# Row parameters spread over the partitions by GpSimd instead of by the load

### What does this kernel compute?

```python
def reference(x, ...):                        # x: (32, 250, 128)
    # token: binarised convolution of 3 taps, then batch norm
    y = conv(sign(x), sign(kernel)) + bias    # (32, 248, 64)
    h = (y - moving_mean) * rsqrt(moving_var + 1e-3) + beta
    # attention on the normalised rows, biased by relative position
    q, k, v = split(layernorm(layernorm(h), ln1_g, ln1_b) @ qkv_w + qkv_b)
    attn = softmax(q @ k.T + rel_bias) * scale
    h = h + layernorm((attn @ v) @ proj_w + proj_b, ln2_g, ln2_b)
    # feed-forward: top 2 of 8 experts, weighted by a softmax over the two
    z = layernorm(h)
    s = z @ Wg.T + bg                         # gate scores
    combine = sum over top 2 of softmax(top 2 of s) * one_hot(index)
    return h + sum_e combine[e] * (relu(z @ W1[e].T + b1[e]) @ W2[e].T + b2[e])
```

### What was edited?

The row parameters are loaded once, into one partition of a new tile `row_one`, at the same place in SyncE's queue. GpSimd, after the batch norm's power and before the first `power` and `residual`, waits for that load and copies the row to all 128 partitions of `rowp` with its partition_broadcast instruction. The semaphore `s_row` is now raised by that instruction, by 1, and the three waits on it are changed to match.

```diff
@@ -100,6 +100,7 @@
         qkv_sb = chan[:, A_QKV:A_PROJ]
         proj_sb = chan[0:C, A_PROJ:A_BN]
         bn_bias, bn_beta, bn_mean, bn_var = (chan[:, A_BN + i:A_BN + i + 1] for i in range(4))
+        row_one = sb("row_one", [1, R_ALL])
         rowp = sb("rowp", [128, R_ALL])
         proj_bias = rowp[:, R_PB:R_G]
         ln2g = rowp[:, R_G:R_B]
@@ -181,7 +182,8 @@
         s_x = [sem(f"x_loaded{b}") for b in range(NB)]
         s_chan = sem("channel_parameters_loaded")
         s_part = sem("partition_parameters_loaded")
-        s_row = sem("row_parameters_loaded")
+        s_one = sem("row_parameters_loaded")
+        s_row = sem("row_parameters_spread")
         s_hank = [sem(f"hankel_loaded{i}") for i in range(2)]
         s_w1 = [sem(f"w1_loaded{i}") for i in range(W1_LOADS)]
         s_w2 = sem("w2_loaded")
@@ -286,7 +288,7 @@
             load_x(0)
             load_x(1)
             load_x(2)
-            sp.dma_start(rowp[:], by_row_in.partition_broadcast(128)).then_inc(s_row, 16)
+            sp.dma_start(row_one[:], by_row_in.unsqueeze(0)).then_inc(s_one, 16)
             load_x(3)
             for i, (lo, hi) in enumerate([(0, HANKEL_ROWS), (HANKEL_ROWS, T)]):
                 first = table_rev[TABLE - 1 - 2 * MID + lo:TABLE - 2 * MID + lo]
@@ -646,7 +648,7 @@
             def residual(b):
 
                 wait_drained(pool, f"conv{b}")
-                pool.wait_ge(s_row, 16)
+                pool.wait_ge(s_row, 1)
                 nc.gpsimd.tensor_tensor(hb[b][:], h[b][:], by_row(ln2b, NJ), ALU.add).then_inc(s_hb, 1)
 
             def add_products(i):
@@ -670,10 +672,14 @@
                 nc.gpsimd.tensor_tensor(total[b][:], acc[2 * s + 1][:, cols], prod[PAIRS * s + PAIRS - 1][:, cols], ALU.add
                                  ).then_inc(s_total[b], 1)
 
+            def spread_rows():
+                pool.wait_ge(s_one, 16)
+                nc.gpsimd.partition_broadcast(rowp[:], row_one[:], channels=128).then_inc(s_row, 1)
+
             nc.gpsimd.memset(ones[:], 1.0)
             nc.gpsimd.memset(half[:], -0.5).then_inc(s_const, 1)
             pool.wait_ge(s_const, 1)
-            bn_powers(); power(LN_IN, 0); residual(0); power(LN_IN, 1); residual(1); residual(2); power(LN_IN, 2)
+            bn_powers(); spread_rows(); power(LN_IN, 0); residual(0); power(LN_IN, 1); residual(1); residual(2); power(LN_IN, 2)
             residual(3); power(LN_IN, 3); power(LN_ATTN, 0); power(LN_FFN, 0); power(LN_ATTN, 1); power(LN_ATTN, 2)
             power(LN_FFN, 1); power(LN_ATTN, 3); power(LN_FFN, 2); power(LN_FFN, 3); add_last(1); add_last(2)
 
@@ -813,7 +819,7 @@
 
             def centre_bias():
 
-                dve.wait_ge(s_row, 16)
+                dve.wait_ge(s_row, 1)
                 nc.vector.bn_stats(bias6[:], proj_bias).then_inc(s_bias, 1)
                 dve.wait_ge(s_bias, 1)
                 nc.vector.bn_aggr(bias_mv[:], bias6[:]).then_inc(s_bias, 1)
```

### What does the profiler show before the change?

The page is one execution under the profiler, slowest core; times in us unless marked ns, Lnnn a source line. Parts: engine busy times, 40 slices in busy tenths (PEclk is TensorE's granted clock), DMA queues, the critical chain, the costliest instruction groups (busy, mean ns, idle before and its releaser), DMA issues.

```text
span 64.1 us, 1459 instructions; the slowest of 8 cores (61.9 to 64.1 us)
## 1 busy us (share of the span) xinstructions
PE 55.9 (87%) x431; PEld 37.1 (58%) x431; DVE 47.0 (73%) x228; ACT 31.4 (49%) x101; POOL 12.9 (20%) x25
## 2 busy tenths in 40 slices
PE   5997999699999989999999999995999999997000
PEld 3776787567688769966554666441643554756000
DVE  0068788949376998999799899974899793999000
ACT  2601561499999895499965577700486000000000
POOL 2050149660003538352200000000000000260000
PEclk9999999999999999999999999999999999999975
DMA  0798899920000000000000012130359991000600
GB/s 0 192 172 144 111 246 215 176 87 10 0 5 0 0 0 0 10 0 0 0 0 5 5 61 73 59 119 25 119 181 253 213 200 30 0 0 0 124 2 3
DMA packets 4765, 4.55 MB, mean 71 GB/s; under 512 B 1625, under 2 KB 4630, under 8 KB 4758
## 3 DMA queue, kind: packets, MB, share of 16 engines
q1 hardware_dynamic: 4358, 4.20, 28.9%
q10 hardware_dynamic: 400, 0.27, 1.4%
HBM read 4.18 MB, written 0.29 MB: 70 GB/s over the span
## 4 chain that ended last, share of the span: by engine, by line
PE 47%; DMA 22%; DVE 8%; SPq 5%; issue 5%; ACT 2%; POOL 1%; DVEq 0%; POOLq 0%
PE bank L462 15%; DMA rowp<-in_by_row 11%; PE bank L476 10%; DMA cbc<-c_dram 9%; PE bank L418 7%; PE bank L400 4%; SPq L278 3%; DMA c_dram<-cT 3%; PE bank L389 2%; PE bank L407 2%; DVE prod L925 2%; DVE prod L933 2%; SPq L269 2%; PE bank L313 2%; PE bank L391 1%
## 5 line engine op out<-in xcount | busy, mean ns | idle before, releaser
L462 PE MATMUL bank<-xT,w_sb 64*128 64x248 f32 (+1 forms) x96 | 15.2, 454 | 0.0
L614 ACT ACTIVATE hid<-bank,part 128x248 f32<-128x248 f32 (+1 forms) x26 | 12.7, 532 | 4.6 <-PE bank L462 4.5
L476 PE MATMUL bank<-hid,w_sb 128*64 128x248 f32 (+1 forms) x104 | 14.2, 424 | 0.0
L916 DVE TENSOR_SCALAR hid<-bank,part 128x248 f32<-128x248 f32 (+1 forms) x22 | 11.7, 562 | 0.8 <-PE bank L462 0.6
L640 POOL TENSOR_TENSOR rstd<-vin,half 124x2 f32<-124x2 f32 x12 | 8.4, 708 | 14.9 <-DVE vin L762 7.5
L476 PEld LDWEIGHTS bank<-hid,w_sb 128*64 128x64 f32 x104 | 7.1, 137 | 6.2 <-issue 3.0
L462 PEld LDWEIGHTS bank<-xT,w_sb 64*128 64x128 f32 x96 | 8.6, 186 | 3.3 <-issue 1.0
L313 PE MATMUL bank<-const-bfloat16-1.0 128*128 128x256 bf16 x46 | 8.4, 315 | 0.8 <-PEq L1034 0.8
L313 PEld LDWEIGHTS bank<-const-bfloat16-1.0 128*128 128x128 bf16 x46 | 5.0, 114 | 2.6 <-issue 1.1
L670 POOL TENSOR_TENSOR total<-acc,prod 128x248 f32<-128x248 f32 x2 | 1.5, 736 | 25.1 <-DVE acc L948 24.9
L925 DVE SCALAR_TENSOR_TENSOR prod<-bank,part,cbc 128x248 f32<-128x248 f32 (+1 forms) x9 | 5.0, 558 | 1.4 <-PE bank L476 1.4
(11 more groups left out here) (99 smaller groups left out, 77.4 us busy)
## 6 DMA issues: line engine op xcount, KB each, us to landing
cbc<-c_dram SPq DMA_DIRECT2D x8, 124.0 KB, 3.8
cbc<-c_dram SPq DMA_DIRECT2D x4, 248.0 KB, 4.4
w_sb<-in_w1T SPq DMA_DIRECT2D x4, 128.0 KB, 6.0
w_sb<-in_w2T SPq DMA_DIRECT2D x1, 512.0 KB, 7.2
x_in<-in_x SPq DMA_DIRECT2D x4, 125.0 KB, 4.1
out<-o SPq DMA_DIRECT2D x4, 56.0 KB
part<-in_by_part ACTq DMA_DIRECT2D x1, 206.0 KB, 3.1
hankel<-in_table_rev SPq DMA_DIRECT2D x1, 162.8 KB, 7.2
```

The costliest lines, as they stand in the source:

```text
L462: last = nc.tensor.matmul(product(name)[:, cols], w1_sb[half_rows(e2), slot, :], xT[s][half_rows(e2), :], start=True, stop=True)
L476: last = nc.tensor.matmul(ps[C * e2:C * e2 + C, 0:cols.stop - cols.start], w2_sb[:, 2 * pair + e2, k, :], hid[2 * (SLOTS * s + slot) + e2] ...
L614: last = nc.scalar.activation(hid[2 * (SLOTS * s + slot) + e2][:], product(name)[:, cols], ACT.Relu, bias=b1_sb[:, unit:unit + 1])
L916: last = nc.vector.tensor_scalar(hid[2 * (SLOTS * s + slot) + e2][:], product(name)[:, cols], b1_sb[:, unit:unit + 1], 0.0, ALU.add, ALU.max)
```

### How long did it take before?

| what | before |
|---|---|
| time, median of 3 runs | 65.97 us (65.73 to 66.11) |
| the profiled execution | core 5, the slowest of 8; its span 64.1 us (cores 61.9 to 64.1) |
| TensorE (PE) busy | 55.9 us, 87% |
| VectorE (DVE) busy | 47.0 us, 73% |
| ScalarE (ACT) busy | 31.4 us, 49% |
| GpSimd (POOL) busy | 12.9 us, 20%, 25 instructions |
| chain that ended last | PE 47%, DMA 22%, DVE 8% |
| load of `rowp` in that chain | 11% of the span |

### What was predicted before the run?

GpSimd's queue sets the pace: free at 4.81 us, plus two exchanges (14.4 us) and the spread (0.45 us), 19.7 us; rstd ends at 21.6, keys begin at 23.1, 11 us later, giving 77 us, range 69 to 83 us.

### Faster or slower?

Run time went up by 21.7%.

| | before | after |
|---|---|---|
| time, median | 65.85 us (4 runs, 65.18 to 66.11) | 79.99 us (4 runs, 79.27 to 80.36) |
| ratio, 95% interval | | 1.2173 (1.2076 to 1.2269) |
| span of the profiled core | 64.1 us (core 5) | 78.5 us (core 7) |
| median span of cores 0 to 3 (die 0) and 4 to 7 (die 1) | 62.7 and 63.6 us | 75.4 and 76.4 us |
| GpSimd busy | 12.9 us | 13.3 us |

The kernel became 14.1 us slower, and GpSimd worked only 0.4 us more. The timeline of GpSimd's engine after the change shows where the time lies; its columns are those of the earlier trace rows, which these lines answer to.

The account below looks back on a forecast made before the run.

Parts of the forecast that it names:

- Two exchanges of code, not one or none: GpSimd's queue around the broadcast: its code brought in, tensor_tensor's brought back; chance 0.55, one exchange 0.29 (69.8 us).
- The price of an exchange: GpSimd's queue at the broadcast: 7.2 us each, from transfers of this stage landing in 4.1 to 7.2 us; two, 14.4 us.
- From the queue to the keys: After rstd of row 1, ending at 21.6 us: first keys 1.52 us later, at 23.1 us, 11 us later than before.
- The clock: TensorE, while it waits for the late keys: its granted clock may fall; no size given.
- Faster if nothing is exchanged: GpSimd's queue without exchanges: small load lands early, rstd of row 1 about 0.85 us earlier, 65.1 us; faster by over 0.5%: 0.12.

### Why was the prediction right, and which terms were mis-sized?

**The main cause.** The change is 14.1 us slower (79.99 us against 65.85 us) because GpSimd stands still twice, once ahead of the broadcast and once ahead of the next tensor_tensor: on the slowest core for 10.93 and 7.24 us, with the reciprocal deviations of the layer norm behind it in the queue. That it exchanges its instruction code there is the theory that the runs fit, not something a trace records. With the same load and the same broadcast but set 10 named at the head of GpSimd's program, the kernel took 65.88 us against 65.91 us before; with the broadcast alone added to the old kernel at the same place, into a tile that nobody reads, 80.66 us against 65.55 us; with the small load alone (the parameters replaced by a constant), 65.49 us against 65.55 us.

**Two exchanges of code, not one or none.** The forecast put them down as the likeliest case, with only the thought that an instruction of another kind needs other code. They showed as two gaps that no semaphore and no recorded transfer ended. The gap behind the broadcast fell away when set 10 was named by hand ahead of it: rstd then started 0.43 us after the broadcast, so the broadcast is not a slow instruction with a short record. What no trace shows is the transfer of the code itself: no queue's packets grew, and between 14 and 24 us the records of the kernel after have 0 GB/s. That code is brought in is the author's reading of what the call that names a set of code did: named ahead of the broadcast, it took away the gap behind it, and named at the head, both.

**The price of an exchange.** The forecast took 7.2 us for each, from the landing time of a large load, 14.4 us in all. On the slowest core it was 18.2 us. The second was right in size (6.6 to 7.6 us on the 8 cores), which is in part luck: on the slowest core it ran from 15 to 22 us, with no load under way, while its price had been read from a load that landed among others. The first was the mis-sized term: 6.4 to 10.9 us in the loading stage, against 5.7 to 6.0 us ahead of the same instruction at 31 to 37 us, when GpSimd had nothing else to do. The forecast took one price for all cores, where the time is that of the slowest; with these 4.5 us of spread between the cores the slowest came out at +14.1 us while the two dies' medians rose by 12.7 and 12.8 us.

**From the queue to the keys.** The forecast had the first keys of the attention 1.52 us after the reciprocal deviations (rstd) of row 1, at 23.1 us. On the slowest core that rstd ends at 24.69 us and the keys begin at 26.70 us, 2.0 us later: the convolutions of the last rows, which before ran in the shadow of the powers, now stand between, at half clock. With the larger first exchange this makes the keys 3.6 us later than forecast; it would be more, had GpSimd's queue not been free 1.0 us sooner in this execution (3.79 us, against the 4.81 us that the forecast read from the kernel before).

**The clock.** The forecast named it without a price, and let it weigh nothing. TensorE stood idle for 12.75 us, its granted clock was 0.50 from 14 to 30 us, and from the keys to the experts' first layer the lag grew from 14.53 to 15.66 us: 1.1 us. The 3.6 us at the keys and this 1.1 us lift 77 us towards the 80 us measured. Against them stand about 0.9 us at the end (from the end of the chain's last work, at 74.6 us after and 59.3 us before, to the end of the span, 3.9 and 4.8 us), of which no run shows the cause. So part of the nearness of 77 to 80 us is errors that offset each other.

**Faster if nothing is exchanged.** The forecast's counter-case, a gain of 0.85 us to 65.1 us, was tried by itself and did not come: with the exchanges away and all else as in the change, the ratio was 1.0011 (0.9971 to 1.0051), a gain of at most 0.3%, or 0.2 us. Here the reading of the trace was too narrow. The old load was a wait of the residual on only 3 of the 8 cores of the profiled execution (0.21, 0.77 and 0.95 us), and on the others `rowp` was there in time. Once it lands early, the rstd of row 1 waits for its variance instead (0.35 us of idle behind hb, released by VectorE), which was the next wait in line. Nor did those three cores alone decide the time. In the same execution of the kernel before, the keys began at 12.54 us on core 4, whose residual had not waited for the load, and at 12.17 us on core 5 and 12.61 us on core 7, whose residuals had. The time is that of the slowest core, so winning on the three leaves others about as late.

**Still open.** That the loads under way lengthen the first exchange is only argued from its place; no run took away the loads and left the spread where it was. The cores don't show a simple rule: on cores 2 and 4 of the kernel after the exchange was over at 10.7 and 10.4 us, while loads still ran, and on the slowest it ended at 14.7 us, after the last of them. Whether exchanges that nobody waits for cost others a little (ratio 1.0144, 0.9993 to 1.0296, with both moved to a stretch where GpSimd had nothing to do) was not settled.

### What carries over to other kernels?

Before putting a new kind of GpSimd instruction into a program, try it alone and look in GpSimd's timeline for gaps put down to "issue" around it, and at the queue behind it; here, for the broadcast, 0.57 us of work came with 18 us of standstill, paid because the very next instructions of that queue feed TensorE. If it must be used, try one set of code named at the head for all of the kernel's GpSimd instructions (here set 10: 65.88 us against 65.91 us), or put the instruction where the queue is empty for 13 us or more, an estimate from the gaps of 5.77 and 7.24 us measured with next to no loads under way (3 and 0 GB/s). And a load that stands in the chain of one core is worth only its lead over the next wait, which is to be read on all cores: here this was too little to measure.

### What did the runs show of the hardware?

- GpSimd's broadcast of 233 columns of float32 from one to 128 partitions took 0.55 to 0.57 us on the profiled core of each run, and at most 0.65 us on any core.
- With set 10 named only at the spread, GpSimd stood idle for 8.31 us, put down to "issue", ahead of the batch norm's power at the head, against 3.00 and 2.26 us of waiting for VectorE in the kernels before and after. With set 10 named at the head, it waited 2.63 us there, for VectorE. Both fit code that stays in GpSimd from one execution to the next; no trace shows that directly.
- In the kernel after, GpSimd stood idle for 6.4 to 10.9 us ahead of the broadcast and for 6.6 to 7.6 us more ahead of the next tensor_tensor, on the 8 cores. With set 10 named ahead of the broadcast, that tensor_tensor started 0.43 us after the broadcast did, on the slowest core.
- TensorE's granted clock, once at half, stayed there for 13 us in which the engine worked without a pause (0.50 from 12 to 25 us with TensorE busy throughout, on the slowest core of the kernel with the code named by hand at the spread), and was back at 1.00 at 26 us. On three other cores of the same execution it was back at 20 or 21 us, so one core's trace doesn't give a fixed duration. In the kernel after, it was back at 31 us on the slowest core.
